# Four graph layers on one core: the last layer's score row by transposes, and three other pieces of work at other steps

## The chip, the cores and the metric

One core of a Trainium2 chip runs the whole kernel. The metric is the device time of one execution, in microseconds (us); the time before is the median of three runs. The engines are TensorE (PE; its weight loads are PEld), VectorE (DVE), ScalarE (ACT), GpSimd (POOL) and SyncE (SP), which issues the transfers. Each works its own queue in order, and they meet on semaphores.

## What is computed

x has 8 batches of 1024 rows and 128 columns; adj is a 1024 x 1024 matrix of zeros and ones. Four layers run one after the other, each as x = layernorm(x + layer(x)). The first three (attention with products as scores, a two-matrix network with batch norms behind a normalized adjacency, and a layer with three weights for diagonal, upper and lower part) don't change here. The last one is a graph attention:

```python
Wh = jnp.einsum('bnf,fo->bno', h, W)
s1 = Wh @ a1
s2 = Wh @ a2
e = s1[:, :, None] + s2[:, None, :]
e = jnp.where(e >= 0, e, ALPHA * e)
e = jnp.where(adj_matrix[None] == 0, -jnp.inf, e)
attention = jax.nn.softmax(e, axis=-1)
h_prime = jnp.einsum('bij,bjo->bio', attention, Wh)
```

So every batch needs s1 as a column (one number per row of the score matrix) and s2 as a row that stands in all 128 partitions (one number per column).

## The kernel before, in words

**The last layer in tiles.** A batch has eight tiles of 128 rows, and each tile has a step, r = 0 to 7. `last_pe`, `last_act` and `last_dve` hold a `body(k)` for TensorE, ScalarE and VectorE, and `l3` one for GpSimd; k is a batch with flags that say whether it has a batch before it (`k.prev`), one behind it (`k.nxt`) and one behind that (`k.after_next`). The bodies run for k = -1 (preparation alone), 0 to 7, and 8 (what is left of batch 7). Batches in the middle run in a hardware loop of two.

**One tile's way.** GpSimd makes 0.2 times the score (`bound`, L1066) in `U3`. VectorE adds row and column and takes the smaller (L793), then masks with the graph and finds the row's bound in `negmax` (the mask pass, L800); in step r it does L793 of tile r and L800 of tile r - 1. ScalarE exponentiates (L701, `exponential`). In the step after, TensorE transposes the tile with eight transposes (L614) into `psT`, and ScalarE copies these into `PT` (L759, two copies). TensorE multiplies pairs of tiles by the values (L678), half a product a step, into two halves of the bank `psO`; the first half of a product waits until the pair before has been copied to `OT` (L727, ScalarE in its steps 5, 7, 1 and 3, behind the exponential). In steps 0 and 4 of the next batch four tiles are turned back (`back`, L593, into `psB`) and ScalarE scales their rows by the reciprocal of the sums (`rows`, L711). GpSimd adds x (L1046) in its steps 3 and 7, VectorE takes statistics (L567, L571) in its steps 3 and 7 behind that step's L793 and L800, ScalarE takes logarithm and exponential of them (L718, L721) in steps 2 and 6, VectorE refines (L855 to L863) and GpSimd normalizes (L1006).

**What is prepared for the batch behind.** While batch b runs, TensorE turns x of batch b + 1 (`x_back`, L687, two groups of four transposes: the first in step 7 of batch b - 1, the second in step 1 of b), and ScalarE copies it into `xT` (L773, `x_turned`). `values_and_scores` (L598) multiplies `xT` by the weights with four columns of score weights beside them, three tiles at a time, in steps 3, 5 and 6; ScalarE copies the result (L733) into `hN`, whose last four columns are `scol`, the score columns. The score row is made on its own in step 2: `xT` against `w_all`, a 128 x 128 block whose columns are all the same (L640), into the bank `psS` of the batch behind, and copied by ScalarE in step 3 to `SJ` (L746). L793 reads the row in `psS`, `bound` its copy in `SJ`. TensorE's bank `psB` is shared by turned x, values and back-turned tiles, so each of these waits until ScalarE has emptied it.

**The order in which GpSimd works.** In step r it makes the bound of tile r + 2, so the next batch's first bound is its work of step 6 and the second that of step 7, ahead of L1046.

**The start.** The preparation for batch 0 is spread over the last eight blocks of the third layer's aggregation (`agg`, L1198) on TensorE: `prep = {1: (1,), 2: (2, 3), 3: (5,), 4: (6, 7)}` says which steps of k = -1 run behind which block.

## Time and profile before

| | |
|---|---|
| median of three runs | 809.67 us (808.41 to 809.72) |
| the profiled execution | 812.39 us, its span 810.6 us |
| TensorE clock over the span, share of full speed | 0.984 |
| time of the last layer in the span | from about 550 to 810.6 us |

All times in the views are counted from the span's start. The page gives busy shares over the whole span; what a batch of the last layer does is read in the timeline and the window views. A timeline line stands for one instruction or several alike in a row (x2, x8), with its start, its length, the engine, the line, what it writes and reads, and in brackets how long the engine had been idle and who ended that. In such a run each next instruction starts a little before the one before it is shown to end, so the distance from start to start is what an instruction costs its queue.

### The profile page before, as it was taken

To read this page: it belongs to the slowest core of one execution; us is meant where nothing else is said; L and a number is where in the kernel's file an instruction comes from. 1 tells how busy PE (TensorE), PEld (TensorE's weight loads), DVE (VectorE), ACT (ScalarE), POOL (GpSimd) and SP (SyncE) were. 2 spreads that over 40 slices of the span, in tenths; PEclk is the share of its full clock that TensorE was granted. 3 is DMA by queue.
4 is the path that set the end of the run, shared out by engine and by line. 5 is a ranking of instruction groups with operands and counts; after the bars stand their busy time and mean duration, and the time that the engine had idled before them with its cause. 6 is when DMAs were issued, how large, how long until landed. Compare 5 with 4: busy or idle time off the path is not lost.

```text
span 810.6 us, 13178 instructions
## 1 busy us (share of the span) xinstructions
PE 759.2 (94%) x3654; PEld 565.6 (70%) x3654; DVE 611.7 (75%) x1585; ACT 565.5 (70%) x1229; POOL 242.5 (30%) x299
## 2 busy tenths in 40 slices
PE   6799999999999999999997899999599999999985
PEld 3566666666666657888545567667488888888874
DVE  2577777868787866777787978643897998999994
ACT  6786777867768684665854943651389898989883
POOL 0110000000000000000202742391456786868751
PEclk9899999999999999999998999999899999999998
DMA  8523010102000000000000000010001110110001
GB/s 296 206 88 94 2 53 0 52 6 72 0 0 0 1 0 1 0 0 1 1 1 0 1 1 1 1 52 27 1 0 40 46 48 14 52 39 27 14 27 39
DMA packets 22974, 26.44 MB, mean 33 GB/s; under 512 B 1168, under 2 KB 18832, under 8 KB 22928
## 3 DMA queue, kind: packets, MB, share of 16 engines
q1 hardware_dynamic: 22928, 25.90, 9.4%
q8 instruction: 20, 0.33, 0.2%
q14 instruction: 26, 0.21, 0.1%
HBM read 17.50 MB, written 4.19 MB: 27 GB/s over the span
## 4 chain that ended last, share of the span: by engine, by line
PE 34%; DVE 11%; ACT 8%; issue 7%; POOL 1%; DVEq 0%; ACTq 0%; POOLq 0%
PE psS L1113 7%; PE psO L678 6%; PE psS L1198 6%; PE psS L1144 3%; PE psT L614 3%; DVE arena L800 2%; ACT H L1306 2%; PE psS L640 1%; DVE arena L793 1%; ACT arena L701 1%; ACT arena L1308 1%; PE psB L598 1%; PE psT L1123 1%; ACT arena L759 1%; DVE bnst L1483 1%
## 5 line engine op out<-in xcount | busy, mean ns | idle before, releaser
L678 PE MATMUL psO<-arena 128*128 128x256 f32 x496 | 119.1, 383 | 6.5 <-ACT arena L727 4.8
L341 PE MATMUL psO<-arena 128*128 128x512 f32 x256 | 120.2, 593 | 0.0
L448 ACT COPY arena<-psT 128x512 f32<-128x512 f32 x128 | 69.0, 590 | 61.1 <-PE psT L325 61.0
L678 PEld LDWEIGHTS psO<-arena 128*128 128x128 f32 x496 | 89.8, 190 | 22.9 <-issue 9.3
L701 ACT ACTIVATE arena<-arena,negmax 128x1024 f32<-128x1024 f32 x64 | 75.1, 1174 | 31.4 <-DVE negmax L800 31.4
L519 DVE SCALAR_TENSOR_TENSOR arena<-psS,G 128x1024 f32<-128x1024 f32 x64 | 77.8, 1216 | 23.6 <-PE psS L292 22.1
L972 POOL TENSOR_SCALAR negmax<-rowmax 128x1 f32<-128x1 f32 x64 | 12.5, 195 | 261.4 <-DVE rowmax L525 261.4
L800 DVE CUSTOM_DVE_ANT_0 arena<-arena,G 128x1024 f32<-128x1024 f32 x64 | 89.1, 1392 | 0.0
L525 DVE CUSTOM_DVE_ANT_0 arena<-psS,arena 128x1024 f32<-128x1024 f32 x64 | 78.4, 1225 | 11.2 <-DVE arena L519 8.8
L614 PE MATMUL psT<-ident,arena 128*128 128x128 f32 x512 | 67.3, 275 | 8.1 <-ACT arena L759 6.6
L453 ACT ACTIVATE arena<-arena,negmax 128x1024 f32<-128x1024 f32 x64 | 74.5, 1165 | 0.0
L759 ACT COPY arena<-psT 128x512 f32<-128x512 f32 x128 | 69.3, 600 | 4.1 <-PE psT L614 4.0
L325 PE MATMUL psT<-ident,arena 128*128 128x128 f32 x512 | 68.1, 277 | 4.3 <-ACT arena L453 4.0
L614 PEld LDWEIGHTS psT<-ident,arena 128*128 128x128 f32 x512 | 60.6, 142 | 16.0 <-ACT arena L701 6.8
L325 PEld LDWEIGHTS psT<-ident,arena 128*128 128x128 f32 x512 | 60.8, 143 | 15.1 <-ACT arena L453 7.1
L290 PE MATMUL psS<-FR 128*128 128x512 f32 x128 | 66.6, 520 | 0.0
L1198 PE MATMUL psS<-H,AT 128*128 128x512 f32 x256 | 63.4, 393 | 2.9 <-issue 1.6
L341 PEld LDWEIGHTS psO<-arena 128*128 128x128 f32 x256 | 43.8, 190 | 31.7 <-issue 31.5
L1113 PE MATMUL psS<-AT,FR 128*128 128x512 f32 x256 | 59.4, 390 | 0.0
L1198 PEld LDWEIGHTS psS<-H,AT 128*128 128x128 f32 x256 | 47.3, 188 | 13.6 <-issue 2.2
L1113 PEld LDWEIGHTS psS<-AT,FR 128*128 128x128 f32 x256 | 48.0, 188 | 10.0
L1006 POOL TENSOR_SCALAR arena<-arena,rstd,nbias 128x128 f32<-128x128 f32 x60 | 38.8, 661 | 47.8 <-DVE nbias L863 47.8
(190 smaller groups left out, 1507.7 us busy)
## 6 DMA issues: line engine op xcount, KB each, us to landing
arena<-xt_dram SPq DMA_DIRECT2D x8, 512.0 KB, 3.9
X<-adj_dram SPq DMA_DIRECT2D x4, 1024.0 KB, 10.5
X<-adjt_dram SPq DMA_DIRECT2D x4, 1024.0 KB, 12.2
X<-x_dram SPq DMA_DIRECT2D x8, 512.0 KB, 4.3
arena<-X SPq DMA_DIRECT2D x8, 512.0 KB, 2.9
out_dram<-arena SPq DMA_DIRECT2D x16, 256.0 KB, 2.3
wl2S<-wl_dram SPq DMA_DIRECT2D x1, 192.0 KB, 8.9
w1tS<-w1t_dram SPq DMA_DIRECT2D x1, 128.0 KB, 10.9
```

The lines of the kernel that those rows point to most:

```text
L325: tr = nc.tensor.transpose(psT[half][:, m * P:(m + 1) * P], T[:, tile % 4, blk * P:(blk + 1) * P], ident[:])
L341: mm = nc.tensor.matmul(psO[:], hN[:, q, m, 0:C], PT[:, hq, m, :], start=(m == 0), stop=(m == NT - 1))
L453: nc.scalar.activation(T[:, r % 4, :], T[:, r % 4, :], ACT.Exp, bias=negmax[:, i:i + 1], accum_out=sums[:, i:i + 1]).then_inc(A["exp_done" ...
L519: nc.vector.scalar_tensor_tensor(U[:, r % 2, :], psS[r % 2][:], 0.0, G[:, r, :], EQ, ALU.max).then_inc(A["zero_done"], 1)
L525: nc.vector.tensor_tensor_reduce(t_now, psS[r % 2][:], U[:, r % 2, :], 1.0 / (DOWN * DOWN), -3e38, ALU.subtract, ALU.max, rowmax[:, i:i + ...
L614: tr = nc.tensor.transpose(psT[half][:, m * P:(m + 1) * P], T[:, tile % 4, blk * P:(blk + 1) * P], ident[:])
L678: mm = nc.tensor.matmul(o, hN[:, q, m, 0:C], PT[:, pair // 2, m, pair % 2 * 2 * P:(pair % 2 + 1) * 2 * P], start=(m == 0), stop=(m == NT - 1))
L701: nc.scalar.activation(T[:, r % 4, :], T[:, r % 4, :], ACT.Exp, bias=negmax[:, i:i + 1], scale=-1.0, accum_out=sums[:, i:i + 1]).then_inc( ...
L759: nc.scalar.copy(PT[:, t // HT, half * HT:(half + 1) * HT, t % HT * P:(t % HT + 1) * P], v4(psT[half][:])).then_inc(A["pt_done"], 1)
L800: nc.vector.tensor_tensor_reduce(T[:, rl % 4, :], T[:, rl % 4, :], G[:, rl, :], 1.0, CLAMP, ALU.add, ALU.min, negmax[:, q * NT + rl:q * NT ...
L1113: mm = nc.tensor.matmul(psS[p][:, q * HN:(q + 1) * HN], FR[:, p, part, m * P:(m + 1) * P], AT[:, m, q * HN:(q + 1) * HN], start=(m == 0 an ...
L1198: mm = nc.tensor.matmul(a_bank(i), a_blk, H[:, 2 * part + kind, m, :], start=(j + part == 0), stop=(j == len(terms) - 1 and part == 1))
```

## The change

The row of scores is no longer a product: with the score column of a tile repeated 128 times as the input, eight transposes give the row in all partitions. `w_all` and the VectorE instruction that made it go. x is turned in steps 6 and 7, both groups for the batch after the next. Values come in steps 2, 3 and 4, the row and its copy in step 5, and the second half of `back` and `rows` in step 5 instead of 4. VectorE's and GpSimd's bodies stay as they are.

```diff
-        w_all = w1t[:, 0:P]
+        VALUES_AT, ROW_AT = (2, 3, 4), 5
@@ last_pe, body
                     if k.prev and r == 0:
                         pe.wait_ge(A["ot_done"], b * 4 - 2)
                         if k.nxt:
-                            pe.wait_ge(A["xt_ok"], b * 2 + 3)
-                        elif k.cur:
-                            pe.wait_ge(A["hn_ok"], b * 3 + 3)
+                            pe.wait_ge(A["xt_ok"], b * 2 + 4)
                         else:
                             pe.wait_ge(A["y0_ok"], b * 2 - 2)
                         back(b - 1, 0)
-                    if k.nxt and r == 1:
-                        if k.prev:
-                            pe.wait_ge(A["y0_ok"], b * 2 - 1)
+                    if k.nxt and r in VALUES_AT:
+                        n = VALUES_AT.index(r)
+                        if n:
+                            pe.wait_ge(A["hn_ok"], b * 3 + 3 + n)
                         else:
-                            pe.wait_ge(A["xt_ok"], b * 2 + 3)
-                        x_back(1 - p, 1)
-                    if k.nxt and r == 2:
-                        pe.wait_ge(A["xt_ok"], b * 2 + 4)
+                            pe.wait_ge(A["xt_ok"], b * 2 + 4)
+                            if k.prev:
+                                pe.wait_ge(A["y0_ok"], b * 2 - 1)
+                            elif k.index == -1:
+                                pe.wait_ge(wa_ok, 4)
+                        values_and_scores(range(3 * n, min(3 * n + 3, NT)))
+                    if k.nxt and r == ROW_AT:
+                        pe.wait_ge(A["hn_ok"], b * 3 + 6)
                         if k.prev:
                             pe.wait_ge(A["leak_done"], b * NT)
-                        elif k.index == -1:
-                            pe.wait_ge(wa_ok, 5)
-                        for q in range(2):
-                            mm = nc.tensor.matmul(psS[1 - p][:, q * HN:(q + 1) * HN], w_all, xT[:, q * HN:(q + 1) * HN],
-                                                  start=True, stop=True)
-                        mm.then_inc(A["sb_ps"], 1)
-                    if k.prev and r == 4:
+                        for t in range(NT):
+                            tr = nc.tensor.transpose(psS[1 - p][:, t * P:(t + 1) * P],
+                                                     scol[:, 1 - p, t, 2:3].broadcast_to([P, P]), ident[:])
+                        tr.then_inc(A["sb_ps"], 1)
+                    if k.prev and r == 5:
                         pe.wait_ge(A["ot_done"], b * 4)
                         if k.nxt:
-                            pe.wait_ge(A["hn_ok"], b * 3 + 4)
+                            pe.wait_ge(A["hn_ok"], b * 3 + 6)
                         else:
                             pe.wait_ge(A["y0_ok"], b * 2 - 1)
                         back(b - 1, 1)
-                    if k.nxt and r in (3, 5, 6):
...
+                    if k.after_next and r == 6:
+                        pe.wait_ge(A["x_in"][p], k.n * 16 + 32)
+                        if k.prev:
                             pe.wait_ge(A["y0_ok"], b * 2)
                         else:
-                            pe.wait_ge(A["hn_ok"], b * 3 + 3 + n)
-                        values_and_scores(range(3 * n, min(3 * n + 3, NT)))
+                            pe.wait_ge(A["hn_ok"], b * 3 + 6)
+                        x_back(p, 0)
                     if k.after_next and r == 7:
-                        pe.wait_ge(A["x_in"][p], k.n * 16 + 32)
-                        pe.wait_ge(A["hn_ok"], b * 3 + 6)
-                        x_back(p, 0)
+                        pe.wait_ge(A["xt_ok"], b * 2 + 5)
+                        x_back(p, 1)
@@ last_act, body
-                    if k.nxt and r == 3:
+                    if k.nxt and r == ROW_AT:
                         act.wait_ge(A["sb_ps"], b + 2)
...
                         nc.scalar.copy(SJ[1 - p], psS[1 - p][:]).then_inc(A["sj_ok"], 1)
...
-                    if k.prev and r in (0, 4) and k.index != B:
-                        rows(b - 1, r // 4)
-                    if k.nxt and r == 1:
-                        x_turned(b * 2 + 4, 1)
-                    if k.nxt and r in (3, 5, 6):
-                        values(b, 1 - p, (3, 5, 6).index(r))
-                    if k.after_next and r == 7:
-                        x_turned(b * 2 + 5, 0)
+                    if k.prev and r in (0, 5) and k.index != B:
+                        rows(b - 1, r // 5)
+                    if k.nxt and r in VALUES_AT:
+                        values(b, 1 - p, VALUES_AT.index(r))
+                    if k.after_next and r in (6, 7):
+                        x_turned(b * 2 + r - 1, r - 6)
@@ the start, TensorE
-            prep = {1: (1,), 2: (2, 3), 3: (5,), 4: (6, 7)}
+            prep = {2: (2, 3), 3: (4, 5), 4: (6, 7)}
...
+                if nb == 1:
+                    pe.wait_ge(A3["xt_ok"], 1)
+                    x_back(0, 1)
@@ the start, ScalarE
-            x_turned(1, 0)
+            for h in range(2):
+                x_turned(1 + h, h)
@@ layer 2, VectorE
-            nc.vector.tensor_scalar(w_all, psO[:, 1:2].broadcast_to([P, P]), -1.0, None, ALU.mult).then_inc(wa_ok, 1)
```

## Rows read from the trace of the kernel before

**Rows 1.** The page, part 1: busy time and share of each engine.

```profile
PE 759.2 (94%) x3654; PEld 565.6 (70%) x3654; DVE 611.7 (75%) x1585; ACT 565.5 (70%) x1229; POOL 242.5 (30%) x299
```

**Rows 2.** The page, part 4: the chain that ended last, by engine.

```profile
PE 34%; DVE 11%; ACT 8%; issue 7%; POOL 1%; DVEq 0%; ACTq 0%; POOLq 0%
```

**Rows 3.** Window of one steady batch: PE, PEld, DVE, ACT, POOL busy, clock, DMA.

```profile
657.06:684.68 27.62, 27.20 (x170) 23.61 (x168) 24.97 (x55) 24.34 (x54) 20.75 (x18) 1.00 0.12 40
```

**Rows 4.** Timeline, one steady batch (last row: the next): start, length, engine, line, operation, idle before.

```profile
655.85 1.22 DVE L800 CUSTOM_DVE_ANT_0 arena<-arena,G 128x1024 f32<-128x1024 f32 x1
...
669.08 1.22 DVE L800 CUSTOM_DVE_ANT_0 arena<-arena,G 128x1024 f32<-128x1024 f32 x1
...
670.43 1.15 ACT L701 ACTIVATE arena<-arena,negmax 128x1024 f32<-128x1024 f32 x1 [1.03 <-DVE negmax L800]
...
671.57 0.99 ACT L746 COPY dinvb<-psS 128x1024 f32<-128x1024 f32 x1
...
672.47 0.37 ACT L727 COPY arena<-psO 128x256 f32<-128x256 f32 x1
672.53 1.25 DVE L800 CUSTOM_DVE_ANT_0 arena<-arena,G 128x1024 f32<-128x1024 f32 x1
672.73 1.08 ACT L759 COPY arena<-psT 128x512 f32<-128x512 f32 x2
...
673.69 0.52 ACT L733 COPY arena<-psB 128x396 f32<-128x396 f32 x1
...
674.07 1.19 ACT L701 ACTIVATE arena<-arena,negmax 128x1024 f32<-128x1024 f32 x1
...
676.52 1.15 ACT L711 ACTIVATE arena<-psB,rsum 128x128 f32<-128x128 f32 x4
...
677.93 2.30 POOL L1046 TENSOR_TENSOR arena<-arena,X 128x512 f32<-128x512 f32 x1 [0.25 <-ACT arena L711]
...
680.26 0.87 DVE L567 BATCH_NORM_STATS2 stats<-arena 128x6 f32<-128x128 f32 x4 [1.16 <-POOL arena L1046]
...
682.26 1.28 DVE L793 SCALAR_TENSOR_TENSOR arena<-psS,arena 128x1024 f32<-128x1024 f32 x1 [0.60 <-PE psT L614]
...
683.46 1.22 DVE L800 CUSTOM_DVE_ANT_0 arena<-arena,G 128x1024 f32<-128x1024 f32 x1
...
691.80 1.27 POOL L1046 TENSOR_TENSOR arena<-arena,X 128x512 f32<-128x512 f32 x1
```

**Rows 5.** The chain in order of time, TensorE's pieces: start, length, engine, output, line.

```profile
667.36 0.87 PE psT L614 x8
668.24 1.72 PE psS L640 x4
669.96 1.73 PE psO L678 x8
...
672.56 0.68 PE psB L598 x6
```

**Rows 6.** The last layer's start: timeline rows, and a window (columns of rows 3).

```profile
562.92 0.63 PE L687 MATMUL psB<-ident,arena 128*128 128x128 f32 x4 [0.56 <-ACT arena L733]
...
587.21 3.50 PE L640 MATMUL psS<-arena,w1tS 128*128 128x512 f32 x4
...
590.75 1.01 ACT L746 COPY spare<-psS 128x1024 f32<-128x1024 f32 x1 [2.71 <-PE psS L640]
...
580.00:600.00 20.00, 14.53 (x75) 11.70 (x76) 17.22 (x37) 14.60 (x30) 9.66 (x12) 0.83 0.01 2
```

**Rows 7.** Timeline: tile 7's L800 in batches 0, 6 and 7; L1046 in 7.

```profile
601.47 1.21 DVE L800 CUSTOM_DVE_ANT_0 arena<-arena,G 128x1024 f32<-128x1024 f32 x1
...
764.51 1.22 DVE L800 CUSTOM_DVE_ANT_0 arena<-arena,G 128x1024 f32<-128x1024 f32 x1
...
786.16 2.31 POOL L1046 TENSOR_TENSOR arena<-arena,X 128x512 f32<-128x512 f32 x1 [3.23 <-ACT arena L711]
...
789.82 1.20 DVE L800 CUSTOM_DVE_ANT_0 arena<-arena,G 128x1024 f32<-128x1024 f32 x1
```

More of the change, by code:

```diff
@@ L649, in body @@
                         back(b - 1, 1)
-                    if k.nxt and r in (3, 5, 6):
-                        n = (3, 5, 6).index(r)
-                        if n == 0:
-                            pe.wait_ge(A["xt_ok"], b * 2 + 4)
-                        elif n == 1 and k.prev:
+                    if k.after_next and r == 6:
+                        pe.wait_ge(A["x_in"][p], k.n * 16 + 32)
+                        if k.prev:
                             pe.wait_ge(A["y0_ok"], b * 2)
                         else:
-                            pe.wait_ge(A["hn_ok"], b * 3 + 3 + n)
-                        values_and_scores(range(3 * n, min(3 * n + 3, NT)))
+                            pe.wait_ge(A["hn_ok"], b * 3 + 6)
+                        x_back(p, 0)
                     if k.after_next and r == 7:
-                        pe.wait_ge(A["x_in"][p], k.n * 16 + 32)
-                        pe.wait_ge(A["hn_ok"], b * 3 + 6)
-                        x_back(p, 0)
+                        pe.wait_ge(A["xt_ok"], b * 2 + 5)
+                        x_back(p, 1)
                     if k.cur and r >= 3 or k.prev and r <= 2:
```

## The prediction

> **What bounds the kernel now.** I first read the page's busy shares [rows 1]: TensorE 94%, VectorE 75%, ScalarE 70%. That says that TensorE is the fullest engine, over stages that differ. The page's chain of waits [rows 2] says something else: TensorE carries only 34% of it, VectorE 11%, ScalarE 8%. So in the stage that the change touches I asked for one batch by itself. In the window of a steady batch [rows 3] TensorE is busy 27.2 us of 27.6, VectorE 25.0, ScalarE 24.3 and GpSimd 20.8, at clock 1.00: nobody has much room, so I need the order of waits and not a share. By the spacing in the chain view [rows 5] a step of it is eight transposes 0.87 plus a half product with the values 1.73; the row product is 1.72 and three value tiles 0.68. Eight steps are 20.8; with the row, eight value tiles (1.8) and four groups of four transposes (0.44 each, half of 0.87) it comes to 26.1 of the 27.6.
>
> Then the timeline of that batch [rows 4]. I follow it from the mask pass L800 of tile 7 at 655.85 to the one of tile 7 a batch later at 683.46. L800 of tile 3 starts 13.23 later (669.08); ScalarE waits 1.03 for it and exponentiates at 670.43 (1.35 later); copies the score row, one pair, PT (two copies) and the values, and comes to the next exponential at 674.07 (3.64); has its PT copies done and starts rows' scaling L711 at 676.52 (2.45); GpSimd adds x in L1046 at 677.93 (1.41); VectorE, which has waited 1.16 for this, takes statistics at 680.26 (2.33); and the next L800 of tile 7 starts at 683.46 (3.20). Sum 27.61: the whole period, closed. **The bound is a ring through three engines**: rows' scaling of the second half, GpSimd's addition, statistics on VectorE in step 7, the mask passes, and the exponentials, which must pass in order before the next scaling. TensorE fits beside it.
>
> **The change, part by part.**
> Row by transposes. Two products (four instructions, 1.72) go; eight transposes of the PT kind come (0.87) [rows 5]. Nothing in the trace loads or streams one column repeated 128 times. It can't well be under the 0.87 of eight ordinary transposes; above, I take the product's 1.72 as the far end. I take 0.87, as the shape is that of L614. TensorE then needs 25.3 a batch. That is no gain by itself, since it isn't the ring.
>
> Row and its copy at step 5. Before, the product ran in step 2 and ScalarE copied in step 3: a step of time between. Now both are in step 5: ScalarE, after its exponential, waits until TensorE has done step 5's eight transposes and the row, and copies (0.90 to the next start, 671.57 to 672.47 [rows 4]). Behind it in ScalarE's queue are the pair copy L727, for which the product of this step waits, the PT copies, and now rows' scaling. The row needs all values, whose last copy is the last work of ScalarE's step 4.
>
> Rows' scaling of the second half at step 5 instead of 4. GpSimd still adds in its step 7, and VectorE still waits for that in its step 7, before tile 0 and the mask pass of tile 7. So the ring is longer. New ring, from the start of L800 of tile 7: to L800 of tile 3 13.23; to tile 4 3.45 (669.08 to 672.53); to tile 5 about 2.4 (1.20 from 682.26 to 683.46, and 1.22): 19.1. Exponential 5 at 20.4 (1.35), done for the next at 21.6 (1.14). TensorE: its product of step 7 waits for the pair copy behind exponential 7, so it starts at 1.35 + 1.14 + 0.37 = 2.9. Then six half products 10.4, six times eight transposes 5.2, value tiles 1.8, one group of four 0.44, the row 0.87: 18.7, and about 1.0 of wait in step 1 (its product needs the pair copy behind exponential 1, which comes behind rows' scaling of the first half). Row ready at 22.6, one later than ScalarE. Copy 0.90, pair 0.26, PT 0.96: scaling at 24.7; addition at 26.15 (1.41); it takes 1.27 at its shortest and 2.30 in this batch, beside a mask pass [rows 4]; here VectorE idles, so 1.3; statistics at 27.4; from there 3.20, of which 0.60 is a gap ahead of tile 0 [rows 4] that may or may not come back, so I take half of it, 2.9: **30.3**.
>
> Now the mean of six periods is (764.51 - 601.47) / 6 = 27.17 [rows 7]. So +3.13 each in six batches, +18.8; the first has no debt from before it, -0.4.
>
> The last batch has no row to copy: 19.1 + 1.35 + 1.14 + 0.26 + 0.96 + 1.41 + 1.3, and 1.5 for the statistics and the mask pass without a tile 0: 27.0 against 25.31 (789.82 - 764.51) [rows 7]: +1.7. GpSimd waits 3.23 for rows' scaling there [rows 7], so the ring holds there too, and the tail behind it is TensorE's, unchanged.
>
> The start. The row of the second batch is now not in step 2 of the first one, where it ran at half clock and took 3.50, with ScalarE waiting 2.71 for it [rows 6]. Three value tiles stand there at twice 0.68, 1.4: about -1.9 (a bit under the difference, as 3.50 holds the last product's tail) if TensorE is what is late, as that wait says. In step 5 of this batch ScalarE waits for the row: about +1.0. In the aggregation before, steps come in twos (2 and 3, 4 and 5, 6 and 7), and each time the second needs a ScalarE copy of the first; one such wait now costs 0.56 [rows 6]. Two more, each between 0.56 and that plus a row's rest, less the 0.85 saved: +0.6 (0 to +1.5). Sum of the start: -0.3, from -2 to +1.5.
>
> x turned at steps 6 and 7. The same transposes and copies, ScalarE's copy moved from step 1 to 6. Nothing. The first group waits on TensorE for rows' scaling (over at 25.8 by the walk above, and TensorE gets there at 26.5); the second for a copy that ScalarE does behind the logarithm, which waits for the statistics. Behind it on TensorE stands the product of step 7, and this waits for exponential 7 in any case. The load on SP's queue follows the same GpSimd scaling as before; it is only needed one step earlier, some ten microseconds after it. Values at 2, 3, 4: covered by steps that lose the row or the scaling. The dropped VectorE instruction for the weights is one small copy far ahead: nothing.
>
> **Sum**: 18.8 - 0.4 + 1.7 - 0.3 = +19.8. The profiled execution took 812.39 (span 810.6), so it would take 832.2; the median of the runs is 2.7 lower, 809.67, and I set the time there: 829.5.
>
> Ends of the unknown: TensorE not late at step 5 (29.3 a period) and the start at -2: 12.8 + 1.3 - 2, about +12, 822. The row at 1.72 and GpSimd's addition at 2.33: 1.9 more a period, 11.4, with the start at +1.5 some +33, 843.
>
> **Rivals.**
> *TensorE is the bound and the change is a gain (0.09).* For it: 94% busy [rows 1], and 27.2 of 27.6 in the batch [rows 3]. If the ring had slack, each of seven batches would shorten by 0.85 and the start by 1.9: -7.9, 801.8. Its place is VectorE's step 7: it decides from the point where GpSimd's addition is over before the mask pass of tile 6 ends. In the trace it is late by 1.16 already [rows 4]; by my walk that pass ends at 22.7 and the addition at 27.4, late by 4.7. The Trainium skill (Perfetto Trace Analysis, Identifying the Most-Contended Engine) says to find the engine with the highest occupancy and optimize it first; by that rule alone this rival would be the forecast. The same page asks next for gaps and their semaphores, and the closed 27.61 speaks for this second reading.
>
> *No change (0.04).* The ring has slack in the long run because exponentials before step 5 come earlier than I have them. ScalarE's steps 1, 3 and 4 do get lighter, by about 0.6 (a copy of x), 0.9 (the row) and 0.7 (rows' scaling for values). But exponentials 3 and on wait for VectorE (1.03 idle [rows 4]), so the lightness buys waiting. Time: 809.7.
>
> *Much slower: TensorE loses its clock or the row is dear (0.09).* TensorE will pause one to two microseconds at step 7 and step 1. In the stretch from 580 to 600 the clock was 0.83, with TensorE busy only 14.5 of 20, and the product took 3.50, about twice its 1.72 [rows 5, 6]; in the steady batch it is 1.00 [rows 3]. If every batch gave one step at half clock, 2.6 more each: 6 x 2.6 = 16 on top, 845. The Trainium skill (TensorE: Matmul & The Clock Gate, Part 4: PE-mode transpose) says that transposes don't count as activity for the full clock. The steady batch at 1.00 [rows 3], with 8.7 us of transposes in it (eight times 0.87 and four times 0.44), shows that this mix bears them.
>
> **How the numbers follow.** The ring as worked: 0.78. Two tenths of a per cent (1.6 us) is about what can be told from no change here. Faster 0.09, same 0.04, slower 0.78 + 0.09 = 0.87. The range from 816 to 841 leaves out the two rivals below it (0.13) and about half of the one above; it takes in the lower end with room for a start that gains more, and all but the corner of the upper.
>
> **What would show it.** Right: the period from L800 of tile 7 to the next is 29 to 31; VectorE's wait for L1046 ahead of its statistics grows from 1.16 to between 4 and 5; ScalarE waits for the row at each step 5; L711 of the second half starts about 4.3 after exponential 5; TensorE idles ahead of the product of step 7. Each failed step shows alone: eight row transposes at 0.87 or not; clock 1.00 or not; the wait at 587 gone or not. Wrong altogether: periods under 27.2, and VectorE's statistics not waiting for GpSimd.

## The result and the profile after

The changed kernel took 838.53 us (median of 4 runs, 836.64 to 839.44) against 809.69 for the kernel before beside it: ratio 1.0354, 95% interval 1.0337 to 1.0371. It is slower by 28.8 us. The profiled execution took 836.64, with a span of 834.7; the one of before had 812.39 and 810.6. So the two profiles differ by 24.1, and the remaining 4.7 is the spread between executions: the one of before lay 2.7 above its median, this one 1.9 below its own. I explain the 24.1. Lines moved in the changed kernel: L796 is the mask pass (L800 before), L789 the addition ahead of it (L793), L699 the exponential (L701), L709 rows' scaling (L711), L744 the copy of the score row (L746), L725 the pair copy (L727), L757 the PT copy (L759), L1042 GpSimd's addition (L1046), L1062 GpSimd's bounds (L1066), L676 the product (L678), L641 the row by transposes. The statistics stay L567.

The page's busy shares and its chain by engine, to be held against [rows 1, 2]:

```profile
PE 758.3 (91%) x3686; PEld 567.5 (68%) x3686; DVE 606.9 (73%) x1584; ACT 567.3 (68%) x1229; POOL 228.8 (27%) x299
...
PE 34%; DVE 12%; ACT 8%; issue 7%; POOL 2%; DVEq 0%; ACTq 0%; POOLq 0%
```

Busy times hardly moved (TensorE 759.2 to 758.3, VectorE 611.7 to 606.9), so the 24 us are idle time. The view of the waits, from 601 to the end (engine, line, what it waited for: us in total, times, longest), says whose:

```profile
DVE stats L567 <- POOL arena L1042: 38.9, 10, 5.8
PE psO L676 <- ACT arena L725: 21.4, 22, 2.0
POOL arena L1062 <- ACT dinvb L744: 19.2, 3, 6.7
POOL arena L1062 <- ACT spare L744: 18.9, 3, 6.4
```

The first was 9.4 in all and 1.3 at its longest before. The other end of the same delay is in the last two: GpSimd stands at the bounds of the next batch's first tiles, which need the copy of the row. Here is one steady batch of the changed kernel, as in [rows 4], from the mask pass of tile 7 to the next (start, length, engine, line, operation, idle before):

```profile
662.43 1.21 DVE L796 CUSTOM_DVE_ANT_0 arena<-arena,G 128x1024 f32<-128x1024 f32 x1
...
675.66 1.22 DVE L796 CUSTOM_DVE_ANT_0 arena<-arena,G 128x1024 f32<-128x1024 f32 x1
...
679.11 1.25 DVE L796 CUSTOM_DVE_ANT_0 arena<-arena,G 128x1024 f32<-128x1024 f32 x1
...
681.49 1.21 DVE L796 CUSTOM_DVE_ANT_0 arena<-arena,G 128x1024 f32<-128x1024 f32 x1
...
682.85 1.17 ACT L699 ACTIVATE arena<-arena,negmax 128x1024 f32<-128x1024 f32 x1
...
684.49 1.04 PE L641 MATMUL psS<-ident,arena 128*128 128x128 f32 x8
...
685.57 1.01 ACT L744 COPY dinvb<-psS 128x1024 f32<-128x1024 f32 x1 [1.46 <-PE psS L641]
...
686.48 0.38 ACT L725 COPY arena<-psO 128x256 f32<-128x256 f32 x1
...
686.74 1.09 ACT L757 COPY arena<-psT 128x512 f32<-128x512 f32 x2
...
686.97 2.23 POOL L1062 TENSOR_SCALAR arena<-dinvb,arena 128x1024 f32<-128x1024 f32 x2 [6.28 <-ACT dinvb L744]
687.70 1.18 ACT L709 ACTIVATE arena<-psB,rsum 128x128 f32<-128x128 f32 x4
...
689.16 1.27 POOL L1042 TENSOR_TENSOR arena<-arena,X 128x512 f32<-128x512 f32 x1
...
690.46 0.87 DVE L567 BATCH_NORM_STATS2 stats<-arena 128x6 f32<-128x128 f32 x4 [5.35 <-POOL arena L1042]
...
693.66 1.22 DVE L796 CUSTOM_DVE_ANT_0 arena<-arena,G 128x1024 f32<-128x1024 f32 x1
```

The reader is to see VectorE idle for 5.35 us ahead of its statistics, and three engines handing one thing on during that time. The times from the first row, beside those that the prediction worked out:

| step of the ring | forecast | measured |
|---|---|---|
| mask pass of tile 3, 4, 5 | 13.23, 16.7, 19.1 | 13.23, 16.68, 19.06 |
| exponential 5 | 20.4 | 20.42 |
| copy of the row starts | 22.6 | 23.14 |
| rows' scaling starts | 24.7 | 25.27 |
| addition starts | 26.15 | 26.73 |
| statistics start | 27.4 | 28.03 |
| next mask pass of tile 7 | 30.3 | 31.23 |

Over six batches the starts of tile 7's pass go from 599.43 to 786.42, a mean period of 31.17 against 27.17 [rows 7]: 24.0 us. The last batch takes 27.42 against 25.31: 2.1. The first of these starts comes 2.04 earlier than before, and the tail is the same to 0.1. That is the 24.1. The 2.04 are a part of the difference between the two profiles, but they can't be put down to the change (see "Last batch and start" below).

TensorE's clock in the steady batch, the same columns as [rows 3]:

```profile
662.43:693.66 31.23, 27.06 (x174) 23.64 (x173) 24.39 (x53) 25.01 (x56) 18.72 (x18) 1.00 0.10 35
```

It does 27.06 in 31.23 now. Its clock held at 1.00 here, but not in every batch. Of the timeline's products behind the pair copy, these three:

```profile
634.28 1.97 PE L676 MATMUL psO<-arena 128*128 128x256 f32 x8 [1.71 <-ACT arena L725]
...
696.55 3.54 PE L676 MATMUL psO<-arena 128*128 128x256 f32 x8 [1.97 <-ACT arena L725]
...
789.41 3.44 PE L676 MATMUL psO<-arena 128*128 128x256 f32 x8 [1.89 <-ACT arena L725]
```

After pauses of 1.97 and 1.89 a half product took 3.54 and 3.44, near twice the usual time, and the granted clock in these stretches is 0.55 and 0.57, so it stood at its lower level (1.2 GHz); after 1.71 it was whole. The length of the pause alone doesn't settle it: in e7_rows_at_4 a half product took 1.99 after a pause of 1.97, in e12_add_first 1.96 after 1.99. The period with 696.55 in it is 31.69, between neighbours of 31.23 and 30.74. The "much slower" rival is thus there, at two products instead of one in every batch.

### The profile page after: what moved, and what is told of

The parts are those of the page before. It is cut to its first block, busy times and chain, and to the rows that moved or that the text cites. A ratio compares the mean times of both kernels' runs of the same rounds, so it can differ in the third digit from the quotient of the medians.

```text
span 834.7 us, 13251 instructions
## 1 busy us (share of the span) xinstructions
PE 758.3 (91%) x3686; PEld 567.5 (68%) x3686; DVE 606.9 (73%) x1584; ACT 567.3 (68%) x1229; POOL 228.8 (27%) x299
## 4 chain that ended last, share of the span: by engine, by line
PE 34%; DVE 12%; ACT 8%; issue 7%; POOL 2%; DVEq 0%; ACTq 0%; POOLq 0%
PE psO L676 7%; PE psS L1109 7%; PE psS L1194 5%; PE psT L614 3%; PE psS L1140 3%; DVE arena L796 2%; ACT H L1305 2%; PE psB L598 2%; ACT arena L1307 1%; DVE arena L789 1%; POOL arena L1042 1%; POOL arena L1062 1%; ACT arena L699 1%; PE psT L1119 1%; DVE stats L567 1%
## 5 line engine op out<-in xcount | busy, mean ns | idle before, releaser
L676 PE MATMUL psO<-arena 128*128 128x256 f32 x496 | 122.7, 391 | 23.7 <-ACT arena L725 22.9
L676 PEld LDWEIGHTS psO<-arena 128*128 128x128 f32 x496 | 91.3, 194 | 39.9 <-ACT arena L725 15.3
L699 ACT ACTIVATE arena<-arena,negmax 128x1024 f32<-128x1024 f32 x64 | 74.7, 1167 | 34.0 <-DVE negmax L796 33.9
L796 DVE CUSTOM_DVE_ANT_0 arena<-arena,G 128x1024 f32<-128x1024 f32 x64 | 85.9, 1342 | 0.0
L614 PE MATMUL psT<-ident,arena 128*128 128x128 f32 x512 | 68.3, 277 | 16.4 <-ACT arena L757 14.8
L614 PEld LDWEIGHTS psT<-ident,arena 128*128 128x128 f32 x512 | 60.5, 143 | 25.6 <-ACT arena L699 7.2
L757 ACT COPY arena<-psT 128x512 f32<-128x512 f32 x128 | 69.0, 595 | 5.3 <-PE psT L614 5.2
L567 DVE BATCH_NORM_STATS2 stats<-arena 128x6 f32<-128x128 f32 x128 | 27.9, 280 | 39.5 <-POOL arena L1042 38.9
```

Source lines behind the costliest of these rows:

```text
L614: tr = nc.tensor.transpose(psT[half][:, m * P:(m + 1) * P], T[:, tile % 4, blk * P:(blk + 1) * P], ident[:])
L676: mm = nc.tensor.matmul(o, hN[:, q, m, 0:C], PT[:, pair // 2, m, pair % 2 * 2 * P:(pair % 2 + 1) * 2 * P], start=(m == 0), stop=(m == NT - 1))
L699: nc.scalar.activation(T[:, r % 4, :], T[:, r % 4, :], ACT.Exp, bias=negmax[:, i:i + 1], scale=-1.0, accum_out=sums[:, i:i + 1]).then_inc( ...
L757: nc.scalar.copy(PT[:, t // HT, half * HT:(half + 1) * HT, t % HT * P:(t % HT + 1) * P], v4(psT[half][:])).then_inc(A["pt_done"], 1)
L796: nc.vector.tensor_tensor_reduce(T[:, rl % 4, :], T[:, rl % 4, :], G[:, rl, :], 1.0, CLAMP, ALU.add, ALU.min, negmax[:, q * NT + rl:q * NT ...
```

## The experiments

Twelve kernels, three to five rounds each, against the kernel before on the same chip (809.3 to 809.7). "Period" is the mean over the same six batches, from one profile each.

| kernel | us | ratio [95%] | period |
|---|---|---|---|
| changed | 838.5 | 1.0354 [1.0337, 1.0371] | 31.17 |
| e1_rows_at_5 | 827.0 | 1.0227 [1.0210, 1.0244] | 29.56 |
| e2_row_early | 831.0 | 1.0261 [1.0235, 1.0286] | 30.03 |
| e3_product_at_5 | 844.9 | 1.0436 [1.0413, 1.0459] | 32.03 |
| e4_stats_late | 852.6 | 1.0542 [1.0525, 1.0560] | 33.10 |
| e5_before_stats_late | 812.4 | 1.0032 [1.0022, 1.0043] | 27.18 |
| e6_stats_late2 | 831.3 | 1.0269 [1.0246, 1.0291] | 29.99 |
| e7_rows_at_4 | 841.4 | 1.0390 [1.0371, 1.0409] | 31.68 |
| e8_rows_4_add_first | 825.3 | 1.0189 [1.0171, 1.0207] | 29.07 |
| e9_x_ahead | 812.2 | 1.0035 [1.0022, 1.0049] | 27.28 |
| e10_half_row | 808.7 | 0.9990 [0.9978, 1.0001] | 27.22 |
| e11_half_row_late | 810.5 | 1.0009 [1.0000, 1.0017] | 27.29 |
| e12_add_first | 843.9 | 1.0428 [1.0410, 1.0445] | 31.92 |

In the four kernels with late statistics (e4, e5, e6, e11) the first of the six periods has no statistics of a second half in it, and is short (24.81 in e5, 27.94 in e6). There the mean of the last five says more: 34.13, 27.66, 30.40 and 27.58, against 31.02 in the changed kernel and 27.24 in the kernel before.

**A. The change taken apart.** First, rows' scaling moved alone, in the kernel before; the second group of values takes its place in step 4:

```
-                    if k.prev and r == 4:
+                    if k.prev and r == 5:
                         pe.wait_ge(A["ot_done"], b * 4)
...
-                    if k.nxt and r in (3, 5, 6):
+                    if k.nxt and r in (3, 4, 6):
...
-                        rows(b - 1, r // 4)
+                        rows(b - 1, r // 5)
```

> The kernel before with one thing moved: the second half of back and of rows' scaling at step 5 instead of 4 (values give way: steps 3, 4, 6 instead of 3, 5, 6); the row stays a product at step 2, copied at 3. Theory (ring: scaling of the second half, GpSimd's addition, statistics, mask pass, exponentials): exponential 5 starts 20.4 us after the mask pass of tile 7, scaling 22.8, addition 24.3, statistics 25.5, next mask pass of tile 7 at 28.5, so a period of 28.5 for 27.2, and with the last batch about 819 us. Rival (TensorE's order of work and the row's place make the whole slowdown): TensorE does the same work here, so 810 plus or minus 2.

Measured 827.0, 17.7 us more, with the row and x left where they were. It missed the 819 by 8. In its timeline exponential 5 starts 21.2 after the pass of tile 7 (658.88), where I had 20.4. It doesn't wait for the mask pass of tile 5: this was over 0.35 before, and its 1.79 beside GpSimd's bounds are no more than the 1.78 that it took in the kernel before (674.91). ScalarE's queue was late: its PT copies had waited 0.20 for TensorE's transposes, and the copy of the moved values stands behind them.

```profile
677.90 1.79 DVE L800 CUSTOM_DVE_ANT_0 arena<-arena,G 128x1024 f32<-128x1024 f32 x1
...
680.04 1.15 ACT L701 ACTIVATE arena<-arena,negmax 128x1024 f32<-128x1024 f32 x1
...
682.80 1.14 ACT L711 ACTIVATE arena<-psB,rsum 128x128 f32<-128x128 f32 x4
...
684.21 1.28 POOL L1046 TENSOR_TENSOR arena<-arena,X 128x512 f32<-128x512 f32 x1 [3.52 <-ACT arena L711]
...
685.52 0.87 DVE L567 BATCH_NORM_STATS2 stats<-arena 128x6 f32<-128x128 f32 x4 [3.42 <-POOL arena L1046]
```

Then the changed kernel with the row as a product in step 2 again, its copy in step 3:

```
-                    if k.nxt and r == ROW_AT:
-                        pe.wait_ge(A["hn_ok"], b * 3 + 6)
+                    if k.nxt and r == 2:
...
-                        for t in range(NT):
-                            tr = nc.tensor.transpose(psS[1 - p][:, t * P:(t + 1) * P],
-                                                     scol[:, 1 - p, t, 2:3].broadcast_to([P, P]), ident[:])
+                        for q in range(2):
+                            mm = nc.tensor.matmul(psS[1 - p][:, q * HN:(q + 1) * HN], w_all, xT[:, q * HN:(q + 1) * HN],
+                                                  start=True, stop=True)
```

> The changed kernel with the row back as a product at step 2 and its copy at step 3 (x is turned in full by then); scaling of the second half stays at step 5. Theory: the ring loses the wait for the row, its copy (0.9) and TensorE's lateness, period 28.5 for 31.2, total 818 to 820. Rival 1 (the row's place is the whole cause): 810. Rival 2 (scaling at step 5 is the whole cause, the row's place nothing): 838.

Measured 831.0, 11 over the range: the late row is worth only 7.5 of the changed kernel's 28.8. What I had left out is TensorE. From its wait in step 1 (the product at 671.84) it works without a pause, and the row product stands in that stretch again. So ScalarE waits for TensorE's transposes in step 4, and exponential 5 starts 21.48 after the pass of tile 7 (662.33), not 20.4:

```profile
682.58 1.07 ACT L757 COPY arena<-psT 128x512 f32<-128x512 f32 x2 [0.54 <-PE psT L615]
...
683.81 1.17 ACT L699 ACTIVATE arena<-arena,negmax 128x1024 f32<-128x1024 f32 x1
```

Rows' scaling starts at 24.28, for 22.8 forecast, and this 1.5 is the whole miss of the period (30.03 for 28.5). And the row as a product, but in step 5:

> The changed kernel with the row at step 5 as a product again (1.72 us instead of 0.87), everything else as changed. Theory: TensorE's row stands on the ring at step 5, since ScalarE waits 1.5 for it, so every batch is 0.85 longer: period 32.0, total about 844. Rival (ScalarE and VectorE alone carry the ring, TensorE has room): 838.5 plus or minus 1. If the transposes brought anything by themselves, this run shows how much.

Measured 844.9, as expected: 6.4 more than the changed kernel, for 0.84 us more of TensorE's time a batch (1.88 for the four instructions in its trace against 1.04). The period grew by 0.86. So in step 5 TensorE's time for the row is paid in full: in the changed kernel TensorE is a part of the ring. Last, the parts that the prediction costed at nothing, alone (x two batches ahead, values at 2, 3, 5; row and rows' scaling as before):

```
+        VALUES_AT, ROW_AT = (2, 3, 5), 5
...
-                    if k.nxt and r == 1:
...
-                        x_back(1 - p, 1)
...
+                    if k.after_next and r == 7:
+                        pe.wait_ge(A["xt_ok"], b * 2 + 5)
+                        x_back(p, 1)
```

> Of the change only x turned two batches ahead (steps 6 and 7) and the values one step earlier (2, 3, 5); the score row stays a product in step 2 with its copy in step 3, rows' scaling of half 2 stays in step 4. Theory (these moves are on no path that sets the end): 808 to 812 us, period 27.0 to 27.4, VectorE's wait for the addition as before. Rival (the x groups at the end of the batch or the values together with rows' scaling hold TensorE): 814 or more.

Measured 812.2, just over the upper end: 2.9 us or 0.35%. Its period grew by 0.11 (0.7 us in six); the other 2 I can't place, since the profiled executions differ by less. From this kernel on, one step each: rows' scaling to step 5, with the last values to step 4, adds 18.7 (831.0); the row by transposes in step 5 adds 7.6 (838.5).

**B. Which path closes the ring?** Two lead from ScalarE's step 5 to VectorE: scaling, addition, statistics; and row copy, GpSimd's bound, tile 0 of the next batch. First the statistics of half 2 were put behind the mask pass of tile 7:

```
-                    if k.prev and r in (3, 7):
-                        h = r // 7
...
+                    if k.before_prev and r == 0:
+                        dve.wait_ge(A["res_ok"], b * 2 - 2)
+                        half_stats(dve, A, Y, b * 2 - 3, 1)
```

> The changed kernel with VectorE's statistics of the second half taken one step later, behind tile 0 and the mask pass of tile 7 (logarithm, refinement and normalization follow later too). That cuts the ring at VectorE. Theory: the wait of 5.4 us for GpSimd ahead of the statistics goes, and the period falls to what TensorE with its waits for pair copies needs, 27 to 28.5: total 808 to 819. Rival (the queue of ScalarE's step 5, through which TensorE's product waits for the pair copy, holds the period up by itself): period above 30, total above 831.

Measured 852.6: worse by 14. Two rows of its waits say why. The refinement, which I had put one step behind, waits for ScalarE's logarithm, and tile 0 waits for its bound, which shows the second path. Besides, TensorE now pauses 4.6 to 4.8 us in each of the six batches, and the half product behind the pause takes 3.75 to 3.78 for 1.99, so its clock is a part of the loss too.

```profile
DVE arena L791 <- POOL arena L1066: 23.5, 6, 4.1
...
DVE newt L855 <- ACT newt L719: 16.7, 6, 2.8
```

The second try moved refinement and norm one and two steps further:

> The changed kernel with the same move of half 2's statistics. Theory (in the changed kernel two paths from the late row copy meet at VectorE, one over the addition and the statistics, one over GpSimd's bound to tile 0 of the next batch; only the first is cut, and the refinement's wait for the logarithm of the run before is gone): 828 to 836 us, VectorE waits at tile 0 for GpSimd's bound. Rival (the statistics alone close the ring): 812 to 820. Rival 2 (what slowed the earlier late-statistics kernel was TensorE's clock, not the waits for the logarithm): still over 845.

Measured 831.3, as the theory had it. The sum of VectorE's waits for the statistics is gone, and what is left is the bound, behind the row, in each batch:

```profile
653.36 1.01 ACT L744 COPY spare<-psS 128x1024 f32<-128x1024 f32 x1 [1.46 <-PE psS L641]
...
654.77 2.23 POOL L1066 TENSOR_SCALAR arena<-spare,arena 128x1024 f32<-128x1024 f32 x2 [6.29 <-ACT spare L744]
...
656.03 1.28 DVE L791 SCALAR_TENSOR_TENSOR arena<-psS,arena 128x1024 f32<-128x1024 f32 x1 [3.13 <-POOL arena L1066]
```

So the late row closes a second ring, only 0.6 us a batch shorter than the first (30.40 for 31.02, by the last five periods). The other side of it: rows' scaling back in step 4, with the row left at 5 (last values behind the product of step 4).

```
-                    if k.prev and r in (0, 5) and k.index != B:
-                        rows(b - 1, r // 5)
+                    if k.prev and r in (0, 4) and k.index != B:
+                        rows(b - 1, r // 4)
```

> The changed kernel with half 2's rows transposed and scaled in step 4 instead of 5, the last two value tiles after step 4's product in their place; the score row stays in step 5 as eight transposes. Theory (GpSimd's two bounds of the next batch wait for the row's copy and stand ahead of the addition of half 2 in its queue, so that the addition comes hardly earlier): period 30 or more, 828 to 835 us, the addition starts right behind the bounds. Rival (the rows' place alone makes the delay): 811 to 818, period 27.3 to 28.2.

Measured 841.4: no gain at all, 2.9 slower even, over the theory's range but far from the rival's. Part of that is an effect of its own: the last values, now behind a product, make ScalarE wait up to 0.9 for them, and the row comes later (exponential 5 starts 22.4 after the pass of tile 7, for 20.4). Scaling is over at 686.8 in its trace, and yet the bounds, ahead of the addition in GpSimd's queue, stand until the row is copied:

```profile
685.62 1.16 ACT L711 ACTIVATE arena<-psB,rsum 128x128 f32<-128x128 f32 x4
...
689.33 1.01 ACT L746 COPY dinvb<-psS 128x1024 f32<-128x1024 f32 x1 [0.23 <-PE psS L642]
...
690.73 2.23 POOL L1064 TENSOR_SCALAR arena<-dinvb,arena 128x1024 f32<-128x1024 f32 x2 [7.00 <-ACT dinvb L746]
```

With the addition ahead of the bounds:

```
+                    if k.prev and r == 6:
+                        add_x(k, 1)
                     if r < NT - 2:
                         bound(k.b, k.p, r + 2, k.prev)
...
-                    if k.prev and r in (3, 7):
+                    if k.prev and r == 3:
+                        add_x(k, 0)
```

> The kernel e7_rows_at_4 with GpSimd's addition of half 2 ahead of the two bounds in its queue (step 6 instead of 7). Theory (now neither the row nor the bounds stand between the rows' scaling and the statistics; the row copy still leads over the bounds to tile 0 of the next batch, with 1.3 us more ahead of them): 812 to 822 us, VectorE's longest wait turns from the addition to the bound of tile 0. Rival (only the place of the rows mattered, the order in GpSimd's queue nothing): the same as e7_rows_at_4 within 2 us.

Measured 825.3, 16 us less for one move in a queue (3.3 above the range I gave). VectorE now waits 1.16 for the one path, the addition, and right after it 1.29 for the other, the bound:

```profile
680.79 2.23 POOL L1055 TENSOR_TENSOR arena<-arena,X 128x512 f32<-128x512 f32 x1 [3.31 <-ACT arena L711]
...
683.06 0.87 DVE L567 BATCH_NORM_STATS2 stats<-arena 128x6 f32<-128x128 f32 x4 [1.16 <-POOL arena L1055]
683.08 1.01 ACT L746 COPY dinvb<-psS 128x1024 f32<-128x1024 f32 x1 [0.23 <-PE psS L642]
...
684.48 2.23 POOL L1069 TENSOR_SCALAR arena<-dinvb,arena 128x1024 f32<-128x1024 f32 x2 [1.46 <-ACT dinvb L746]
...
685.75 1.28 DVE L791 SCALAR_TENSOR_TENSOR arena<-psS,arena 128x1024 f32<-128x1024 f32 x1 [1.29 <-POOL arena L1069]
```

The fourth corner, the addition first with scaling left in step 5:

> The changed kernel with GpSimd's addition of half 2 ahead of the two bounds (as in e8_rows_4_add_first, but rows' scaling stays in step 5): the fourth corner beside the changed kernel (838.5), e7_rows_at_4 (841.4) and e8_rows_4_add_first (825.3). Theory (scaling and row copy come so close together that either order of the addition and the bounds keeps the other waiting; each edit alone is worth nothing, both together 13 us): 835 to 842 us. Rival (the order in GpSimd's queue alone was the delay): 824 to 829.

Measured 843.9, 2 over the range, and nothing like the rival. So the corners are 838.5 (neither), 843.9 and 841.4 (one each), 825.3 (both): each edit alone costs a little, together they save 13. What the addition first costs alone is to be seen on VectorE: the bounds now run beside its passes, and what reads SBUF twice stretches. The pass of tile 3 starts 14.50 after that of tile 7 (679.07), for 13.23 in the changed kernel. Most of this is the 0.4 and 0.7 by which the two instructions shown are longer:

```profile
664.57 1.62 DVE L796 CUSTOM_DVE_ANT_0 arena<-arena,G 128x1024 f32<-128x1024 f32 x1
...
666.30 0.89 DVE L853 SCALAR_TENSOR_TENSOR newt<-mv,newt 128x4 f32<-128x4 f32 x1
```

**C. What bounds the kernel before?** The prediction said the ring, with TensorE beside it. One of the row's two products left out; ScalarE copies the first half of the row twice:

```
-                        for q in range(2):
+                        for q in range(1):
```

> The kernel before with one of the two products of the score row left out (the copy takes the first half twice), which takes 0.85 us a batch from TensorE and nothing from the ring over the statistics. Theory of the prediction (TensorE fits beside the ring, the ring alone is the bound): 809 within 1, VectorE's waits for the addition unchanged or longer. Rival (TensorE is the bound of the kernel before): 802 to 804. Third reading (both tie, each holding the other by the product's wait for the pair copy): 806 to 808.

Measured 808.7, ratio 0.9990, period 27.22 against 27.17: 0.85 us less of TensorE's work a batch changes the period not at all. It refutes the rival, that TensorE is the bound. One part of the theory failed: VectorE's wait for the addition, which was to stay or grow, fell from 9.4 to 6.9 in all, and its mask pass took 1498 ns on the mean for 1457 (680 to 760). What the ring lost in waiting, VectorE spent in longer passes. Then the ring cut at the statistics:

> The kernel before with half 2's statistics (VectorE) moved from step 7 of the steady batch to step 0 of the next one, behind the mask pass of tile 7 (their logarithm goes to step 0, refinement to step 2, norm to step 3, so that none waits for another engine's late turn). Theory (even in the kernel before the ring over the statistics is what VectorE waits for, up to 1.3 us in each batch, and TensorE's short pauses follow from it): about 1 us a batch comes free, 803 to 808 us. Rival (TensorE's 27.2 us of pieces in a 27.2 us period is the bound of the kernel before, the wait only takes up slack): 810 within 1. Rival 2 (the bound of tile 0, GpSimd's behind the row copy, is as late as the statistics): 810 within 1 too, with VectorE waiting for GpSimd's bound in place of its sum. Second rival on the other side (the later norm holds the copy out or the next x): over 812.

Measured 812.4: no gain, a loss of 0.3%, so the theory of this run fell. And both edits:

> The kernel e5_before_stats_late (half 2's statistics moved behind the mask pass of tile 7) with one of the two products of the row left out. Late statistics alone gave 812.4. Theory (in the kernel before TensorE and the ring tie; with the ring cut TensorE is the bound, so less work on it now pays whole): 5 us under e5_before_stats_late, 806 to 808. Rival (the late statistics' own waits, VectorE for the logarithm, hold it): 811 or more.

Measured 810.5: only 2 less than with late statistics alone, between the two cases; the last five periods are 27.58 for 27.66. So TensorE isn't what holds the period when that ring is cut. What may hold it instead is seen in windows of 80 us, first of the kernel before, then of e5_before_stats_late (columns of [rows 3]):

```profile
680.00:760.00 80.00, 78.21 (x479) 67.66 (x478) 74.11 (x155) 71.03 (x159) 60.42 (x55) 1.00 0.10 33
```

```profile
680.00:760.00 80.00, 77.48 (x480) 67.24 (x478) 76.40 (x155) 70.82 (x159) 61.96 (x54) 1.00 0.10 33
```

VectorE goes from 74.1 to 76.4 busy with the same number of instructions: the time that it no longer waits for the addition is spent in longer ones, and its mask pass takes 1523 ns on the mean instead of 1457. That VectorE's own time is then the limit is my reading of this view; no run took work from it. None of the twelve kernels beats the kernel before by more than can be told from no change.

## Why the prediction was right, and where it was off

**The bound.** Right in what decided the case: TensorE isn't the bound before the change, and a ring made longer costs time. e10_half_row takes work from TensorE and nothing comes of it; e1_rows_at_5 moves one stage of the ring and 17.7 us come of it. That the ring alone is the bound isn't shown: with the ring cut at the statistics (e5_before_stats_late) nothing is gained either. VectorE, busy 24.97 of 27.62 [rows 3], may be just as close; this is argued from that run and its window, and not shown. The prediction applied the rule of the most-contended engine to TensorE's busy share. The Trainium skill (Perfetto Trace Analysis, Identifying the Most-Contended Engine) says to optimize the engine with the highest occupancy first, but to judge TensorE by its weight loads and by the share of peak work that it reaches, not by its busy time. In the batch of [rows 3] weight loads are 23.61 of 27.62, under VectorE's 24.97, so by the weight loads VectorE comes first and not TensorE, and the "faster" rival wouldn't follow from it.

**The row's price.** The value 0.87 was right: the eight transposes last like those of L614 (1.04 from first start to last end for either). One sentence under it was wrong. I wrote that nothing in the trace loads or streams one column repeated 128 times. The kernel before does it once, in another layer, from a column of `dinv`; its row, in the view by lines, gives the price exactly:

```profile
L303 PE MATMUL psS<-ident,dinv 128*128 128x128 f32 x8 | 1.0, 272 | 0.0
```

With it the far end of 1.72 would have been left out.

**The walk.** Every stage of this ring was named in its order, and each time up to exponential 5 was met to 0.04. The whole period was sized at 30.3 and measured 31.23 in the batch shown, 31.17 on the mean: three terms were short. The row's copy came 0.54 late. TensorE's product of step 7 started at 2.90, as worked out, and its wait in step 1 was even shorter (0.72 for 1.0):

```profile
665.33 1.99 PE L676 MATMUL psO<-arena 128*128 128x256 f32 x8 [1.49 <-ACT arena L725]
...
671.96 1.99 PE L676 MATMUL psO<-arena 128*128 128x256 f32 x8 [0.72 <-ACT arena L725]
```

But its pieces took 19.5 instead of 18.7. I had summed spacings from the chain. These leave out that three of the six half products cost 1.83 and not 1.73 to the next start, that eight transposes ahead of a wait end 1.04 and not 0.87 after their start (twice, in step 1 and with the row), and 0.1 at the values. From scaling to statistics another 0.1. And the 0.60 ahead of tile 0, of which I took half, came back whole: 0.3. The mean period is 0.87 over the 30.3; times six this is 5.2 of the 5.6 by which the batches exceed the forecast (24.0 against 18.4). The rest is the 0.4 that I took off for the first period, which is the longest (31.87). Three of the signs that the prediction named lie just outside what it gave: the mean period (29 to 31), VectorE's wait of 5.35 (4 to 5), and rows' scaling 4.85 behind exponential 5 (4.3).

**The parts of the ring.** The walk fits the changed kernel, but taken apart it gives wrong prices: it makes rows' scaling in step 5 worth 1.3 a batch and the late row 1.8 (28.5 was expected of e1 and e2, between 27.2 and 30.3). Measured, scaling is worth 2.4 (e1_rows_at_5) to 2.8 (e2_row_early against e9_x_ahead), and the late row, on top of it, 1.1. Without the late row, TensorE's own work between steps 1 and 4 holds exponential 5, which the walk didn't ask since it had the row waiting for TensorE in any case. The two errors have opposite signs, so the sum is nearer than the price of scaling alone.

**The sum.** For the profiled execution 832.2 was worked out and 836.6 measured, 4.4 short. The six periods were sized 5.6 too small and the last batch 0.4; the start came out 1.7 lower than forecast and hid a part of this, and that is luck. The other 4.6 of the 9.0 between 829.5 and 838.5 come of the 2.7 that I took off to reach the median, where this profile lay 1.9 below its own.

**The wait that I left out.** The prediction names what is queued behind ScalarE's wait for the row, but not GpSimd: its two bounds (2.23 us) wait for the copy of the row and stand ahead of the addition. In the changed kernel this costs 0.3 a batch (they end at 689.19, rows' scaling at 688.9). But it is why undoing either part gives little: e7_rows_at_4 is held by it, and e6_stats_late2 shows the row's own path, only 0.6 short of the first.

**Last batch and start.** The last batch: +2.1 for a forecast of +1.7. The start: -2.0 for -0.3. The first exponential starts 1.46 earlier (570.90 against 572.36), already in the aggregation. But this isn't the change: e5, whose start is the same as in the kernel before, has it at 570.19, e10 and e11 (one product less) at 569.43 and 569.09, and the eight kernels whose start is that of the changed kernel, or nearly, lie between 570.12 and 572.42. The profile of the kernel before was a late one. So the +0.6 that I had for two more waits between the steps that come in pairs is neither confirmed nor refuted. The first batch itself gave -0.6 where -0.9 was worked out; that too is within what kernels with the same first batch differ by (from first exponential to tile 7's pass 28.53 in the changed kernel, 29.70 in e4, 28.11 in e6). Its parts are as foreseen: the wait of 2.71 at 587 is gone, three value tiles stand in its place at half clock, and ScalarE waits 1.11 for the row.

```profile
585.74 1.53 PE L598 MATMUL psB<-w3a,arena 128*128 128x132 f32 x6
...
595.61 1.01 ACT L744 COPY spare<-psS 128x1024 f32<-128x1024 f32 x1 [1.11 <-PE psS L641]
```

**x turned ahead, values earlier.** Costed at nothing; e9_x_ahead gives 2.9 us, of which 2 stay open. Small, but not nothing.

**The rivals.** Faster: refuted by e10_half_row. No change: ScalarE did become lighter in steps 1, 3 and 4, and the lightness bought waiting, as the prediction said against it: its exponentials waited 18.6 for mask passes, for 16.2 before (601 to the end). Clock lost: present in two products, not in each batch; after the other pauses, of up to 1.7 us, the clock was whole. The rule that transposes don't count as activity (the Trainium skill, TensorE: Matmul & The Clock Gate, Part 4: PE-mode transpose) did no harm here either: the steady batch at clock 1.00 has eight more transposes in it.

## What to carry to other kernels

When shares say one engine and the timeline closes a ring of waits, price each moved stage by where it stands in the ring: half of the row's product taken away in step 2 gave nothing, and 0.84 more of it in step 5 cost 0.86 a batch. Go through every queue behind the moved result, GpSimd's too; a buffer fill that waits for it, ahead of the work that you care about, makes a second ring, and then two edits that do nothing alone can be worth 13 us together. And an engine that has room beside a ring can join it when the ring changes, as TensorE did here. A change that lowers the busiest engine's time and puts one result a step later can be a loss.

## What the runs showed of the hardware that I had not expected

VectorE and GpSimd hold each other up, and it decides close cases. Of the mask pass and GpSimd's addition, the one that starts first keeps its length and the other stretches. Before the change the pass starts first: it takes 1.21, and the addition behind it 2.30 [rows 4]. In the changed kernel, in step 3, the addition starts 0.07 before the pass: it takes 1.27, and the pass 2.29.

```profile
677.88 1.21 DVE L800 CUSTOM_DVE_ANT_0 arena<-arena,G 128x1024 f32<-128x1024 f32 x1
```

```profile
670.77 1.27 POOL L1042 TENSOR_TENSOR arena<-arena,X 128x512 f32<-128x512 f32 x1
670.84 2.29 DVE L796 CUSTOM_DVE_ANT_0 arena<-arena,G 128x1024 f32<-128x1024 f32 x1
```

The second grows by 1.03 and 1.08, a little less than the first had still to go (1.16 and 1.20). Beside GpSimd's bounds a pass took 1.39 to 1.79, and in e12_add_first a refinement step on 4 elements a partition 0.89 instead of 0.16. The addition L789, whose large operand comes from PSUM, kept its 1.25 beside the bounds (669.66 in the changed kernel). This agrees with the Trainium skill (GPSIMD Engine Reference, 1. Specifications), which names contention with VectorE instructions that have two SBUF inputs; the mask pass has two.

And a repeated column as the input of a TensorE transpose costs what any other column block does: 272 and 273 ns for one, 1.04 us for eight.
